# Cross-attention block on one core: the context turned by 32x32 blocks on the vector engine, its loads cut into column quarters

## The chip, the core and the metric

The kernel runs on 1 core of a Trainium2 chip. The metric is device microseconds (us) of one execution. A core has a matrix engine (PE, with its weight loads shown apart as PEld), a vector engine (DVE), a scalar engine (ACT), GpSimd (POOL) and a sync engine (SP) that only issues DMAs here; all engines run their own instruction streams in order and meet at semaphores.

## The reference, cut to what matters

The whole is one transformer layer: cross-attention of 32 batches of 32 queries onto 32 contexts of 257 rows, a self-mixing stage, and a top-2 mixture of experts. The change lies in the cross-attention alone:

```python
q = query @ Wq                       # [32, 32, 1024], 32 heads of 32
k = key @ Wk                         # key = value = context, [32, 257, 1024]; 8 KV heads of 32
v = value @ Wv
scores = einsum('bhqd,bhkd->bhqk', q, repeat(k, 4)) * 32 ** -0.5
out = einsum('bhqk,bhkd->bhqd', softmax(scores), repeat(v, 4))
x = x + out.reshape(b, 32, 1024) @ Wo
```

Products run in fp32 accuracy as three passes over a high part and a low part of each operand (high x high, high x low, low x high; the constant `PASSES`). The high part of a tile is a rounded copy, made by ACT, the low part is tile minus high part.

## The kernel before, in words

`attend` first makes all queries (lines 797 to 833 on PE) and then walks the 32 contexts in a software pipeline of 34 steps `b`, each of 8 slots `s` (loops at lines 477, 629 and 847, one on each of ACT, DVE and PE). In step `b`:

- PE projects keys and values of context `b` and, in slots 6 and 7, the first half of the keys of context `b+1` (`project`, line 733): 12 matmuls a slot over `cT`, the turned context with its high and low part, and `wkv`.
- Each slot also does one of the 8 KV heads of context `b-1`: a score matmul (line 856), the negated row maximum on DVE (line 635), the exponential on ACT (line 487), the normalization of the head before on DVE (lines 625, 627), a turn of the probabilities on PE (`turn_prob`, line 761) and a copy of the turned tile by DVE or ACT (`copy_turned`, line 269; `turned_by_scalar` says who). Slot 2 holds the 48 small products with the values of context `b-2` (`times_values`).
- The keys must get from their projected layout into a layout with high and low parts stacked over the partitions (`kcat`). That goes through DRAM, on the SP queue: ACT makes `kT` high and DVE `kT` low in slot 2 (lines 493, 650), SP stores each part to `k_scratch` (line 337, 258 KB each) and, when a part has landed, loads it back with two DMAs (line 343), so four DMAs of 258 KB, each into one group of 32 partitions. The first score matmul of step `b+1` waits for all four (line 853).
- GpSimd issues the loads of the queries (`qcat`, four DMAs of 128 KB, line 382) once the last score of context `b-2` is done, and places the last keys (line 391).

The context itself: `cx` holds two contexts, each 128 partitions x 2 rows x 1024 columns, loaded as one DMA of 128 runs of 8 KB (`context_rows`, line 145; line 319). PE turns it by 16 transposes of 128x128 (`turn_context`, line 703, quarters `m` of 4 transposes each in slots 1, 3, 5 and 7) into PSUM banks 0 and 1; ACT makes the high part out of PSUM (`context_high`, line 438) and DVE the low part (`context_low`, line 566), 512 columns each, four times a context.

The order of SP's work in the loop of line 324 is written out by hand: for each `b`, first `load_context(b)`, which loads context `b+2` once context `b` has been turned (line 318; that was over during step `b-1`), then the two stores of the keys of `b`, then the four loads of `kcat`:

```python
for b in range(B):
    ...
    load_context(b)                               # waits cT_done >= 4b+4, loads b+2
    sp.wait_ge(klast_ready, 2 * b + 2)
    for part, ready in enumerate((kT_h_ready, kT_l_ready)):
        sp.wait_ge(ready, b + 1)
        sp.dma_start(k_dram[part, par], ...)
    ...
    for part in range(2):
        sp.wait_ge(k_stored[part], 16 * b + 16)
        for c in (part, part + 2):
            sp.dma_start(kcat[par][c * DH:(c + 1) * DH, ...], ...)
```

Of the kernel before, what the change touches and what calls it, by code (L numbers as in the profile page):

```python
# [12 lines left out]
ALU = mybir.AluOpType  # L13
# [22 lines left out]
PASSES = ((0, 0), (0, 1), (1, 0))  # L36

# [17 lines left out]
class Shared:  # L55

    def __init__(self, nc, ctx):
        sb = lambda *a: ctx.enter_context(nc.sbuf_tensor(*a))
        self.sem = sem = lambda n: ctx.enter_context(nc.semaphore(n))  # L60
        self.ident = sb("ident", [P, P], F32)
        self.base = base = nc.sbuf_base
        sb("shared_map", [P, 4 * SLOT + 4 * D], F32)
        self.at = lambda name, offset, shape, dtype=F32: nc.alloc_sbuf_tensor_at(name, shape, dtype, offset=base + offset)
        self.wkv = [self.at("wkv_" + part, HIGH1 + i * SLOT_BYTES // 2, [P, KC, 2 * KV], F32R) for i, part in enumerate("hl")]
        self.cx = self.at("cx", STAGE, [P, 2, 2, D])
# [15 lines left out]
        self.cx_loaded = [sem("cx_loaded0"), sem("cx_loaded1")]  # L82
# [62 lines left out]
def context_rows(context, b):  # L145
    return context[b:b + 1, 0:2 * P, :].rearrange("o (p a) n -> p (o a n)", a=2)
# [12 lines left out]
def turned_by_scalar(a):  # L159
    return (1, 3, 4, 6, 7) if a == B - 1 else (1, 4, 7)  # L160
# [12 lines left out]
def attend(nc, sh, x, wq, wk, wv, wo, context, q_dram, k_dram, vlast_dram):  # L173
# [4 lines left out]
    with ExitStack() as ctx:  # L178
# [27 lines left out]
        cl = sh.at("cl", extra + 48 * KB, [B, D])  # L206
        cT = [sh.at("cT_" + part, LOW0 + i * half, [P, 2, KC, 2 * P], F32R) for i, part in enumerate("hl")]
# [21 lines left out]
        cT_ps, k_ps, v_ps, s_ps = banks[0:2], banks[2], banks[3], banks[4:6]  # L229
# [21 lines left out]
        cT_done, cT_h_ready, cT_l_ready = sem("cT_done"), sem("cT_h_ready"), sem("cT_l_ready")  # L251
# [24 lines left out]
        def _(sp):  # L276
# [10 lines left out]

            load_x(0)
# [5 lines left out]
            sp.dma_start(cl[:, :], context[:, 2 * P, :]).then_inc(cl_loaded, 16)  # L294
            for n, w in enumerate((wk, wv)):
                sp.dma_start(wkv_raw[:, :, n * KV:(n + 1) * KV], w.rearrange("(c p) n -> p c n", p=P)).then_inc(wkv_loaded[n], 16)
# [10 lines left out]
            for b in range(2):  # L307
                sp.dma_start(cx[:, b, :, :].rearrange("p a n -> p (a n)"), context_rows(context, b)).then_inc(cx_loaded[b], 16)
# [6 lines left out]

            def load_context(b):
                if b + 2 < B:
                    sp.wait_ge(cT_done, 4 * b + 4)
                    sp.dma_start(cx[:, b % 2, :, :].rearrange("p a n -> p (a n)"), context_rows(context, b + 2)).then_inc(cx_loaded[b % 2], 16)
# [4 lines left out]
            for b in range(B):  # L324
# [8 lines left out]
                load_context(b)  # L333
# [16 lines left out]
            sp.wait_ge(cT_done, 4 * B)  # L350
# [4 lines left out]
        def _(pool):  # L355
# [43 lines left out]

            place_last_keys(0)  # L400
            load_qcat(0)
            for b in range(1, B):
                place_last_keys(b)
                load_vl(b - 1)
                load_qcat(b)
            load_vl(B - 1)

        @block.scalar
        def _(act):
# [14 lines left out]
            def wkv_high(*chunks):  # L424
                for n in range(2):
                    act.wait_ge(wkv_loaded[n], 16)
                for c in chunks:
                    act.activation(wkv[0][:, c, :], wkv_raw[:, c, :], ACT.Copy).then_inc(wkv_h_ready, 1)
# [9 lines left out]
            def context_high(b, m):  # L438
                if b >= 2:
                    act.wait_ge(v_done, b - 1)  # L440
                act.wait_ge(cT_done, 4 * b + m + 1)
                act.activation(cT[0][:, b % 2, 2 * m:2 * m + 2, :].rearrange("p a n -> p (a n)"), cT_ps[m % 2][:, :], ACT.Copy).then_inc(cT_h_ready, 1)  # L442
# [29 lines left out]
            for m in range(4):  # L472
                context_high(0, m)
            context_high(1, 0)
            act.wait_ge(pads_ready, 4)

            for b in range(STEPS):
                project, next_one, heads, rest = stage(b)
                par = b % 2
                for s in range(NG):  # L480
                    if next_one and s in (2, 4, 6):
                        context_high(b + 1, s // 2)
                    if s == 0 and 1 <= b and next_one:
                        context_high(b + 1, 0)
# [34 lines left out]
                    if (b, s) == (B - 2, 7):  # L519
                        act.wait_ge(cT_done, 4 * B)  # L520
                        act.activation(sh.ot_first[0][:, :, :], oT[:, 0, :, :], ACT.Copy).then_inc(sh.ot_h_ready, 1)
# [5 lines left out]
        def _(dve):  # L527
# [38 lines left out]
            def context_low(b, m):  # L566
                dve.wait_ge(cT_h_ready, 4 * b + m + 1)
                high = cT[0][:, b % 2, 2 * m:2 * m + 2, :].rearrange("p a n -> p (a n)").bitcast(F32)
                dve.tensor_tensor(cT[1][:, b % 2, 2 * m:2 * m + 2, :].rearrange("p a n -> p (a n)"), cT_ps[m % 2][:, :],
                                  high, ALU.subtract).then_inc(cT_l_ready, 1)  # L570
# [47 lines left out]
            for m in range(4):  # L618
                context_low(0, m)
            context_low(1, 0)  # L620
# [8 lines left out]
            for b in range(STEPS):  # L629
                project, next_one, heads, rest = stage(b)  # L630
                par = b % 2
                for s in range(NG):
# [3 lines left out]
                    if next_one and s in (2, 4, 6):  # L636
                        context_low(b + 1, s // 2)
                    if s == 0 and 1 <= b and next_one:
                        context_low(b + 1, 0)
# [27 lines left out]
        def _(pe):  # L667
# [35 lines left out]
            def turn_context(b, m):  # L703
                if m == 0:
                    pe.wait_ge(cx_loaded[b % 2], 16 * (b // 2) + 16)
                if 4 * b + m >= 2:
                    pe.wait_ge(cT_l_ready, 4 * b + m - 1)
                for k in range(2 * m, 2 * m + 2):
                    for a in range(2):
                        n = (k % 2) * 2 + a  # L710
                        o = pe.transpose(cT_ps[m % 2][:, n * P:(n + 1) * P], cx[:, b % 2, a, k * P:(k + 1) * P], ident[:, :])  # L711
                o.then_inc(cT_done, 1)

# [19 lines left out]
            def project(b, s, first):  # L733

                if s < 2 and b < B:
                    keys(b, s + 2, first)
                elif 2 <= s < 6 and b < B:
                    if s == 2 and first and b >= 1:
                        pe.wait_ge(v_copied, b)
                    values(b, s - 2, first)  # L740
                elif s >= 6 and b + 1 < B:
                    if first:
                        pe.wait_ge(cT_l_ready, 4 * (b + 1) + 2 * (s - 6) + 2)
                        if s == 6 and b >= 0:
                            pe.wait_ge(kT_l_ready, b + 1)
                    keys(b + 1, s - 6, first)

            def first_product(k):

                if k == 0:  # L750
                    pe.wait_ge(sh.ot_l_ready, 1)
                    pe.wait_ge(cT_l_ready, 4 * B)
# [63 lines left out]
            pe.wait_ge(cl_loaded, 16)  # L816
# [6 lines left out]
            for n in range(2):  # L823
                pe.wait_ge(wkv_loaded[n], 16)
# [10 lines left out]
            for m in range(4):  # L835
                turn_context(0, m)
            pe.wait_ge(q_l_ready, 8 * NQ)
            pe.wait_ge(wkv_l_ready, KC)
            pe.wait_ge(cT_l_ready, 2)
            for first in (True, False):  # L840
                keys(0, 0, first)
            pe.wait_ge(cT_l_ready, 4)
            turn_context(1, 0)
# [3 lines left out]
            for b in range(STEPS):  # L847
                project_on, next_one, heads, rest = stage(b)
                for s in range(NG):
# [948 lines left out]
```

## Time and profile before

| | us |
|---|---|
| median of 3 runs | 1073.28 (1070.55 to 1075.49) |
| span of the profiled execution, first to last instruction | 1067.7 |
| PE busy in the span | 1043.5 |
| DVE busy | 634.3 |
| ACT busy | 477.1 |
| POOL busy | 238.8 |

The profiled execution shows its span; no time of its own besides it is listed, and the median of the runs lies 5.6 us above that span. Times of the trace count from the first instruction. A row of a timeline gives start, duration, engine, line, operation, output <- inputs; the bracket says how long the engine had been idle and what ended that. A row of the groups by line gives the count, the busy time, the mean of one in ns, and the idle time just before. "SPq" is SP's queue: its duration is that of the issue, and the landing is told apart. PEclk is the clock granted to PE, as a share of full speed.

### The profile page before, as it was taken

To read this page: it belongs to the slowest core of one execution; us is meant where nothing else is said; L and a number is where in the kernel's file an instruction comes from. 1 tells how busy PE (TensorE), PEld (TensorE's weight loads), DVE (VectorE), ACT (ScalarE), POOL (GpSimd) and SP (SyncE) were. 2 spreads that over 40 slices of the span, in tenths; PEclk is the share of its full clock that TensorE was granted. 3 is DMA by queue.
4 is the path that set the end of the run, shared out by engine and by line. 5 is a ranking of instruction groups with operands and counts; after the bars stand their busy time and mean duration, and the time that the engine had idled before them with its cause. 6 is when DMAs were issued, how large, how long until landed. Compare 5 with 4: busy or idle time off the path is not lost.

```text
span 1067.7 us, 25475 instructions
## 1 busy us (share of the span) xinstructions
PE 1043.5 (98%) x9059; PEld 955.9 (90%) x9060; DVE 634.3 (59%) x1665; ACT 477.1 (45%) x1129; POOL 238.8 (22%) x413
## 2 busy tenths in 40 slices
PE   9999999999999999999999999799999899999996
PEld 9999999999999999999999999677777688888885
DVE  6641266666666666666666667768888444454220
ACT  4321255555555555545555556532325154554331
POOL 2000212121212121212121211045354323222332
PEclk9999999999999999999999999999999999999998
DMA  9424577565656666565657666365438697577332
GB/s 340 148 80 143 185 244 205 161 198 168 192 171 188 179 181 181 179 184 175 189 172 199 227 170 196 104 225 97 105 92 250 150 338 235 145 257 248 81 77 38
DMA packets 78572, 189.47 MB, mean 177 GB/s; under 512 B 16480, under 2 KB 27104, under 8 KB 74368
## 3 DMA queue, kind: packets, MB, share of 16 engines
q1 hardware_dynamic: 64096, 154.15, 46.5%
q0 software_dynamic: 14368, 33.88, 13.1%
q8 instruction: 69, 1.13, 0.5%
q14 instruction: 39, 0.32, 0.1%
HBM read 148.66 MB, written 44.56 MB: 181 GB/s over the span
## 4 chain that ended last, share of the span: by engine, by line
PE 92%; DMA 2%; DVE 2%; issue 1%; POOL 1%; ACT 0%; POOLq 0%; SPq 0%; DVEq 0%; ACTq 0%
PE bank L1751 18%; PE bank L728 17%; PE bank L719 17%; PE bank L680 9%; PE bank L1589 8%; PE bank L767 6%; PE bank L711 5%; PE bank L786 4%; PE bank L856 3%; PE bank L1657 1%; DMA out_x<-x 1%; PE bank L1623 1%; PE bank L756 1%; PE bank L1666 1%; PE bank L1601 1%
## 5 line engine op out<-in xcount | busy, mean ns | idle before, releaser
L487 ACT ACTIVATE prob<-bank,nmax 128x257 f32<-128x257 f32 x256 | 121.8, 476 | 237.8 <-DVE nmax L635 237.8
L635 DVE TENSOR_REDUCE nmax<-bank 128x1 f32<-128x257 f32 x256 | 108.8, 425 | 153.9 <-PE bank L856 153.8
L728 PE MATMUL bank<-wkv_h,cT_h 128*128 128x256 f32 x512 | 154.5, 302 | 0.0
L719 PE MATMUL bank<-cT_h,wkv_h 128*128 128x256 f32 x512 | 154.3, 301 | 0.0
L728 PE MATMUL bank<-wkv_h,cT_l 128*128 128x256 f32 x512 | 144.6, 282 | 0.0
L719 PE MATMUL bank<-cT_h,wkv_l 128*128 128x256 f32 x512 | 144.3, 282 | 0.0
L728 PE MATMUL bank<-wkv_l,cT_h 128*128 128x256 f32 x512 | 144.1, 282 | 0.0
L719 PE MATMUL bank<-cT_l,wkv_h 128*128 128x256 f32 x512 | 144.0, 281 | 0.0
L382 POOL DMA_DIRECT2D qcat<-q_scratch x128 | 70.2, 555 | 271.5 <-PE bank L856 268.4
L1751 PE MATMUL bank<-w_h,rows_h 128*128 x272 | 108.7, 400 | 0.0
L1751 PE MATMUL bank<-w_l,rows_h 128*128 x272 | 107.3, 394 | 0.0
L1751 PE MATMUL bank<-w_h,rows_l 128*128 x272 | 107.3, 394 | 0.0
L767 PE MATMUL bank<-ident,prob 128*128 128x128 f32 x512 | 99.6, 276 | 3.6 <-DVE pT L273 1.9
L1484 DVE TENSOR_TENSOR rows_l<-bank,rows_h 128x512 fp32r<-128x512 f32 x42 | 26.9, 682 | 121.5 <-ACT rows_h L1280 121.5
L627 DVE TENSOR_SCALAR prob<-prob,rsums 128x257 f32<-128x257 f32 x256 | 92.0, 359 | 9.1
L728 PEld LDWEIGHTS bank<-wkv_h,cT_h 128*128 128x128 f32 x512 | 97.3, 190 | 0.0
L719 PEld LDWEIGHTS bank<-cT_l,wkv_h 128*128 128x128 f32 x512 | 97.2, 190 | 0.0
L728 PEld LDWEIGHTS bank<-wkv_l,cT_h 128*128 128x128 f32 x512 | 97.2, 190 | 0.0
L719 PEld LDWEIGHTS bank<-cT_h,wkv_h 128*128 128x128 f32 x512 | 96.9, 189 | 0.0
L719 PEld LDWEIGHTS bank<-cT_h,wkv_l 128*128 128x128 f32 x512 | 96.8, 189 | 0.0
L728 PEld LDWEIGHTS bank<-wkv_h,cT_l 128*128 128x128 f32 x512 | 96.7, 189 | 0.0
L442 ACT ACTIVATE cT_h<-bank 128x512 fp32r<-128x512 f32 x128 | 76.6, 599 | 36.9 <-PE bank L711 36.9
(223 smaller groups left out, 2387.2 us busy)
## 6 DMA issues: line engine op xcount, KB each, us to landing
kcat<-k_scratch SPq DMA_DIRECT2D x128, 258.0 KB, 4.2
cx<-in_context SPq DMA_DIRECT2D x32, 1024.0 KB, 7.1
raw<-in_expert_w SPq DMA_DIRECT2D x48, 512.0 KB, 7.0
qcat<-q_scratch POOLq DMA_DIRECT2D x128, 128.0 KB, 3.1
k_scratch<-kT_h SPq DMA_DIRECT2D x32, 258.0 KB, 2.4
k_scratch<-kT_l SPq DMA_DIRECT2D x32, 258.0 KB, 2.6
x_in<-in_x SPq DMA_DIRECT2D x16, 512.0 KB, 7.5
expert_raw<-in_expert_w SPq DMA_DIRECT2D x16, 512.0 KB, 7.7
```

What stands on the lines that cost most here:

```text
L382: pool.dma_start(qcat[c * DH:(c + 1) * DH, par, :, :].rearrange("d (g j) n -> d g (j n)", g=4).bitcast(F32), q_dram[c // 2, b].rearrange(" ...
L442: act.activation(cT[0][:, b % 2, 2 * m:2 * m + 2, :].rearrange("p a n -> p (a n)"), cT_ps[m % 2][:, :], ACT.Copy).then_inc(cT_h_ready, 1)
L487: act.activation(prob[1 - par][:, s, 0:SK], s_ps[s % 2][:, 0:SK], ACT.Exp, bias=nmax[:, 1 - par, s:s + 1], accum_out=sums[:, 1 - par, s:s ...
L627: dve.tensor_scalar(prob[a % 2][:, i, 0:SK], prob[a % 2][:, i, 0:SK], rsums[:, i:i + 1], None, ALU.mult).then_inc(prob_ready, 1)
L635: dve.reduce_max(nmax[:, 1 - par, s:s + 1], s_ps[s % 2][:, 0:SK], AXX, negate=True).then_inc(max_done, 1)
L680: o = pe.matmul(q_ps(UNITS * g + u)[:, m % 2 * GT:(m % 2 + 1) * GT], wq_s[w][:, k, m * P:(m + 1) * P], xT[g % 2][t][:, k, :], start=(m % 2 ...
L711: o = pe.transpose(cT_ps[m % 2][:, n * P:(n + 1) * P], cx[:, b % 2, a, k * P:(k + 1) * P], ident[:, :])
L719: o = pe.matmul(k_ps[:, j * 256:(j + 1) * 256], wkv[w][:, k, j * P:(j + 1) * P], cT[t][:, b % 2, k, :], start=(j == 0 and k == 0 and n == ...
L728: o = pe.matmul(v_ps[:, a * KV:(a + 1) * KV], cT[t][:, b % 2, k, a * P:(a + 1) * P], wkv[w][:, k, KV:2 * KV], start=(a == 0 and k == 0 and ...
L767: o = pe.transpose(turn_ps[:, c * P:(c + 1) * P], prob[a % 2][:, i, c * P:(c + 1) * P], ident[:, :])
L1589: o = pe.matmul(o_ps[h][:, :], ot[a][:, t % 2, k, :], wo_s[b][k][:, h * 512:(h + 1) * 512], start=(k == 0 and m == 0), stop=(k == KC - 1 a ...
L1751: o = pe.matmul(y_ps[par][h][:, :], gT[a][:, par, k * P:(k + 1) * P], w[b][:, bass.ds(slot_at + (k * D + h * 512), 512)], start=(k == 0 an ...
```

## The change

The context is loaded as four DMAs of 32 partitions each: partitions 32i to 32i+31 get column quarter i (256 columns) of all 256 rows, 8 rows to a partition, in runs of 1 KB. DVE turns it with two `transpose` instructions a context (slots 0 and 2 of the step before its use), each over 128 partitions x 1024 elements, which turn every 32x32 block in its place; the sequence of rows and of the contracted columns comes out permuted, and the weights `wk`, `wv` and the last context rows are loaded in the same permutation (four DMAs each in place of one). The turned context `cxT` lies in SBUF. ACT makes the high part in two instructions of 128x1024 (slots 1 and 3), DVE the low part of chunks 0 to 3 (slot 3), GpSimd that of chunks 4 to 7. The 16 PE transposes a context are gone, and with them the use of two PSUM banks. `cx` holds one context in place of two, so the load of context `b+2` now waits until DVE has turned context `b+1`, which is in step `b`. ACT copies 5 of the 8 turned probability tiles instead of 3.

```diff
-        self.cx = self.at("cx", STAGE, [P, 2, 2, D])
+        self.cx = self.at("cx", STAGE, [P, P * 2 // BLK, QD])
...
-def context_rows(context, b):
-    return context[b:b + 1, 0:2 * P, :].rearrange("o (p a) n -> p (o a n)", a=2)
+def context_rows(context, b, i):
+
+    return context[b, 0:2 * P, i * QD:(i + 1) * QD].rearrange("(t a) n -> t a n", t=BLK)
+
+
+def quadrant(i):
+    return slice(i * BLK, (i + 1) * BLK)
+
+
+def weight_rows(w, i):
+
+    return w[i * QD:(i + 1) * QD, :].rearrange("(c d) n -> d c n", d=BLK)
...
 def turned_by_scalar(a):
-    return (1, 3, 4, 6, 7) if a == B - 1 else (1, 4, 7)
+    return (1, 3, 4, 6, 7)
...
+        cxT = sh.at("cxT", STAGE + 8 * KB, [P, KC, 2 * P])
...
+            def load_context(b):
+                if b >= 1:
+                    sp.wait_ge(cxT_ready, 2 * b)
+                for i in range(QU):
+                    sp.dma_start(cx[quadrant(i), :, :], context_rows(context, b, i)).then_inc(cx_loaded, 16)
+
...
-            sp.dma_start(cl[:, :], context[:, 2 * P, :]).then_inc(cl_loaded, 16)
+            for i in range(QU):
+                sp.dma_start(cl[:, :].rearrange("b (k i d) -> b k i d", i=QU, d=BLK)[:, :, i, :],
+                             context[:, 2 * P, i * QD:(i + 1) * QD].rearrange("b (k d) -> b k d", d=BLK)).then_inc(cl_loaded, 16)
             for n, w in enumerate((wk, wv)):
-                sp.dma_start(wkv_raw[:, :, n * KV:(n + 1) * KV], w.rearrange("(c p) n -> p c n", p=P)).then_inc(wkv_loaded[n], 16)
+                for i in range(QU):
+                    sp.dma_start(wkv_raw[quadrant(i), :, n * KV:(n + 1) * KV], weight_rows(w, i)).then_inc(wkv_loaded[n], 16)
...
-            for b in range(2):
-                sp.dma_start(cx[:, b, :, :].rearrange("p a n -> p (a n)"), context_rows(context, b)).then_inc(cx_loaded[b], 16)
+            load_context(0)
...
             store_q(2)
-
-            def load_context(b):
-                if b + 2 < B:
-                    sp.wait_ge(cT_done, 4 * b + 4)
-                    sp.dma_start(cx[:, b % 2, :, :].rearrange("p a n -> p (a n)"), context_rows(context, b + 2)).then_inc(cx_loaded[b % 2], 16)
+            load_context(1)
...
-                load_context(b)
+                if b + 2 < B:
+                    load_context(b + 2)
                 sp.wait_ge(klast_ready, 2 * b + 2)
...
+            def context_low(b):
+                pool.wait_ge(cT_h_ready, 2 * b + 2)
+                pool.tensor_tensor(cT[1][:, b % 2, 4:KC, :], cxT[:, 4:KC, :], cT[0][:, b % 2, 4:KC, :].bitcast(F32), ALU.subtract).then_inc(cT_l_ready[1], 1)
+
             place_last_keys(0)
+            context_low(0)
             load_qcat(0)
+            context_low(1)
             for b in range(1, B):
                 place_last_keys(b)
                 load_vl(b - 1)
                 load_qcat(b)
+                if b + 1 < B:
+                    context_low(b + 1)
...
-            def context_high(b, m):
+            def context_high(b, h):
                 if b >= 2:
                     act.wait_ge(v_done, b - 1)
-                act.wait_ge(cT_done, 4 * b + m + 1)
-                act.activation(cT[0][:, b % 2, 2 * m:2 * m + 2, :].rearrange("p a n -> p (a n)"), cT_ps[m % 2][:, :], ACT.Copy).then_inc(cT_h_ready, 1)
+                act.wait_ge(cxT_ready, 2 * b + h + 1)
+                act.activation(cT[0][:, b % 2, 4 * h:4 * h + 4, :], cxT[:, 4 * h:4 * h + 4, :], ACT.Copy).then_inc(cT_h_ready, 1)
...
-                    if next_one and s in (2, 4, 6):
+                    if next_one and s in (1, 3):
                         context_high(b + 1, s // 2)
-                    if s == 0 and 1 <= b and next_one:
-                        context_high(b + 1, 0)
...
+            def turn_context(b, h):
+
+                if h == 0:
+                    dve.wait_ge(cx_loaded, 16 * QU * (b + 1))
+                if b >= 1:
+                    dve.wait_ge(cT_l_ready[h], b)
+                dve.transpose(cxT[:, 4 * h:4 * h + 4, :].rearrange("p k (a t) -> p a k t", t=BLK),
+                              cx[:, :, h * QD // 2:(h + 1) * QD // 2].rearrange("p a (k d) -> p a k d", d=BLK)).then_inc(cxT_ready, 1)
+
+            def context_low(b):
+                dve.wait_ge(cT_h_ready, 2 * b + 1)
+                dve.tensor_tensor(cT[1][:, b % 2, 0:4, :], cxT[:, 0:4, :], cT[0][:, b % 2, 0:4, :].bitcast(F32), ALU.subtract).then_inc(cT_l_ready[0], 1)
...
-                    if next_one and s in (2, 4, 6):
-                        context_low(b + 1, s // 2)
-                    if s == 0 and 1 <= b and next_one:
-                        context_low(b + 1, 0)
+                    if next_one and s in (0, 2):
+                        turn_context(b + 1, s // 2)
+                    if next_one and s == 3:
+                        context_low(b + 1)
...
-                        pe.wait_ge(cT_l_ready, 4 * (b + 1) + 2 * (s - 6) + 2)
+                        pe.wait_ge(cT_l_ready[s - 6], b + 2)
...
-                    if s in (1, 3, 5) and next_one:
-                        turn_context(b + 1, s // 2 + 1)
-                    if s == 7 and b + 2 < B:
-                        turn_context(b + 2, 0)
```

## Rows read from the trace of the kernel before

**Rows 1.** The page: the span, and the chain that ended last, by line.

```profile
span 1067.7 us, 25475 instructions
...
PE bank L1751 18%; PE bank L728 17%; PE bank L719 17%; PE bank L680 9%; PE bank L1589 8%; PE bank L767 6%; PE bank L711 5%; PE bank L786 4%; PE bank L856 3%; PE bank L1657 1%; DMA out_x<-x 1%; PE bank L1623 1%; PE bank L756 1%; PE bank L1666 1%; PE bank L1601 1%
```

**Rows 2.** Windows, one steady step: length, busy of PE to POOL, PEclk, DMA.

```profile
347.66:365.26 17.60, 17.60 (x189) 17.25 (x193) 11.77 (x35) 9.20 (x28) 3.02 (x7) 1.00 0.62 181
```

**Rows 3.** Timeline of SP's queue in the same step.

```profile
348.57 0.34 SPq L337 DMA_DIRECT2D k_scratch<-kT_h  x1
...
351.00 1.75 SPq L343 DMA_DIRECT2D kcat<-k_scratch  x4
355.69 0.35 SPq L319 DMA_DIRECT2D cx<-in_context  x1
```

**Rows 4.** Line 343, its four DMAs issued from 351.00 to 352.31.

```profile
DMA to landing us min/median/max: 3.2/4.3/5.3
```

**Rows 5.** Timeline of PE at the start of step 32.

```profile
677.50 0.36 PE L856 MATMUL bank<-kcat,qcat 128*128 128x258 f32 x1 [2.70 <-issue]
```

**Rows 6.** Groups by line: operations that the change removes, adds or resembles.

```profile
L569 DVE TENSOR_TENSOR cT_l<-bank,cT_h 128x512 fp32r<-128x512 f32 x128 | 87.0, 681 | 10.1 <-ACT cT_h L442 10.1
L711 PE MATMUL bank<-ident,cx 128*128 128x128 f32 x512 | 76.7, 273 | 1.2 <-DVE cT_l L569 1.2
...
L1565 DVE TENSOR_TENSOR w_l<-raw,w_h 128x1024 f32 x48 | 55.7, 1222 | 17.3 <-ACT w_h L1328 17.3
...
L1130 POOL TENSOR_TENSOR x<-x,y 128x512 f32<-128x512 f32 x16 | 21.2, 1345 | 0.4
...
L518 ACT ACTIVATE wo_h<-wo_raw 128x1024 fp32r<-128x1024 f32 x8 | 8.4, 1055 | 0.0
...
L1372 DVE TENSOR_SCALAR y<-x,mean_var,rstd 128x1024 f32<-128x1024 f32 x8 | 6.5, 813 | 7.7 <-POOL rstd L1115 7.7
...
L1456 DVE STREAM_TRANSPOSE probT<-prob 32x32 f32<-32x32 f32 x32 | 6.5, 203 | 4.4 <-ACT prob L1259 4.1
```

**Rows 7.** Timeline of PE: first score of a step, context turn, third score.

```profile
360.18 0.28 PE L856 MATMUL bank<-kcat,qcat 128*128 128x258 f32 x1
...
363.10 0.60 PE L711 MATMUL bank<-ident,cx 128*128 128x128 f32 x4
...
364.25 0.28 PE L856 MATMUL bank<-kcat,qcat 128*128 128x258 f32 x1
```

**Rows 8.** Timeline of DVE: the maximum of that third score.

```profile
364.58 0.43 DVE L635 TENSOR_REDUCE nmax<-bank 128x1 f32<-128x257 f32 x1 [1.43 <-PE bank L856]
```

**Rows 9.** Line 337, the two key stores issued at 348.57 and 349.32.

```profile
DMA to landing us min/median/max: 2.4/2.4/2.4
```

**Rows 10.** Line 337, the two stores at 138.4 and 139.0, behind a context load.

```profile
DMA to landing us min/median/max: 4.1/4.1/4.1
```

**Rows 11.** Line 319, the context load issued at 355.69.

```profile
DMA to landing us min/median/max: 4.9/4.9/4.9
```

**Rows 12.** Line 319, the context load issued at 373.27, beside the qcat loads.

```profile
DMA to landing us min/median/max: 7.8/7.8/7.8
```

**Rows 13.** Timelines of DVE and PE, from the queries into the first steps.

```profile
114.24 0.68 DVE L569 TENSOR_TENSOR cT_l<-bank,cT_h 128x512 fp32r<-128x512 f32 x1
...
132.85 0.36 PE L856 MATMUL bank<-kcat,qcat 128*128 128x258 f32 x1
```

**Rows 14.** Timelines of DVE and POOL where both read SBUF.

```profile
700.56 1.22 DVE L1348 TENSOR_TENSOR rows_l<-oT,rows_h 128x1024 fp32r<-128x1024 f32 x1
...
700.73 3.44 POOL L1130 TENSOR_TENSOR x<-x,y 128x512 f32<-128x512 f32 x2
...
714.57 2.55 POOL L1130 TENSOR_TENSOR x<-x,y 128x512 f32<-128x512 f32 x2
```

**Rows 15.** Windows after the last matmul (columns as in group 2).

```profile
1059.40:1062.00 2.60, 0.00 (x0) 0.00 (x0) 0.00 (x0) 0.69 (x1) 1.00 (x1) 1.00 0.01 3
1062.00:1067.60 5.60, 0.00 (x0) 0.00 (x0) 0.00 (x0) 0.00 (x0) 0.63 (x1) 0.51 0.56 85
```

More of the change, by code:

```diff
@@ L36 @@
 PASSES = ((0, 0), (0, 1), (1, 0))
+QU, BLK = 4, 32
+QD = D // QU
 SLOT = KC * D
@@ L81, in __init__ @@
         self.block = ctx.enter_context(nc.Block(no_gpsimd_drain=True))
-        self.cx_loaded = [sem("cx_loaded0"), sem("cx_loaded1")]
+        self.cx_loaded = sem("cx_loaded")
 def wait_apart(eng, sem, value, passed):
@@ L228, in attend @@
         clT_ps, klT_ps, kvl_ps = banks[0][:, 0:KC * B], banks[0][:, KC * B:KC * B + 2 * B], banks[1][:, 0:P]
-        cT_ps, k_ps, v_ps, s_ps = banks[0:2], banks[2], banks[3], banks[4:6]
+        k_ps, v_ps, s_ps = banks[2], banks[3], banks[4:6]
         turn_ps, last_ps = banks[6][:, 0:2 * P], banks[6][0:NG, 2 * P:3 * P]
@@ L250, in attend @@
         wo_h_ready, wo_l_ready = sem("wo_h_ready"), sem("wo_l_ready")
-        cT_done, cT_h_ready, cT_l_ready = sem("cT_done"), sem("cT_h_ready"), sem("cT_l_ready")
+        cxT_ready, cT_h_ready, cT_l_ready = sem("cxT_ready"), sem("cT_h_ready"), [sem("cT_l_ready0"), sem("cT_l_ready1")]
         k_done, kT_h_ready, kT_l_ready, klast_ready = sem("k_done"), sem("kT_h_ready"), sem("kT_l_ready"), sem("klast_ready")
@@ L349, in _ @@
             load_wo(KC - 1)
-            sp.wait_ge(cT_done, 4 * B)
+            sp.wait_ge(cxT_ready, 2 * B)
             for t in range(2):
@@ L425, in wkv_high @@
                 for n in range(2):
-                    act.wait_ge(wkv_loaded[n], 16)
+                    act.wait_ge(wkv_loaded[n], 16 * QU)
                 for c in chunks:
@@ L471, in _ @@
             q_high(3, 2, 3)
-            for m in range(4):
-                context_high(0, m)
-            context_high(1, 0)
+            for h in range(2):
+                context_high(0, h)
             act.wait_ge(pads_ready, 4)
@@ L519, in _ @@
                     if (b, s) == (B - 2, 7):
-                        act.wait_ge(cT_done, 4 * B)
+                        for h in range(2):
+                            act.wait_ge(cT_l_ready[h], B)
                         act.activation(sh.ot_first[0][:, :, :], oT[:, 0, :, :], ACT.Copy).then_inc(sh.ot_h_ready, 1)
@@ L564, in q_low @@
                                                  op0=ALU.mult, op1=ALU.subtract).then_inc(q_l_ready, 1)
[L566 to L570, printed above, removed]
+            def turn_context(b, h):
[8 more added lines that the diff above has]
+                dve.tensor_tensor(cT[1][:, b % 2, 0:4, :], cxT[:, 0:4, :], cT[0][:, b % 2, 0:4, :].bitcast(F32), ALU.subtract).then_inc(cT_l_ready[0], 1)
             statistics(0)
@@ L617, in _ @@
             q_low(3, 2, 3)
-            for m in range(4):
-                context_low(0, m)
-            context_low(1, 0)
+            for h in range(2):
+                turn_context(0, h)
+            context_low(0)
             def normalize(a, i):
@@ L701, in queries @@
                             q_part(g, m, k)
[L703 to L712, printed above, removed]
             def keys(b, quarter, first):
@@ L751, in first_product @@
                     pe.wait_ge(sh.ot_l_ready, 1)
-                    pe.wait_ge(cT_l_ready, 4 * B)
                 pe.wait_ge(wo_l_ready, k + 1)
@@ L815, in _ @@
             queries(2, 2, 3)
-            pe.wait_ge(cl_loaded, 16)
+            pe.wait_ge(cl_loaded, 16 * QU)
             pe.wait_ge(xT_l_ready, 2 * NT)
@@ L823, in _ @@
             for n in range(2):
-                pe.wait_ge(wkv_loaded[n], 16)
+                pe.wait_ge(wkv_loaded[n], 16 * QU)
             for k in range(KC):
@@ L834, in _ @@
             pe.wait_ge(kl_l_ready, 1)
-            for m in range(4):
-                turn_context(0, m)
             pe.wait_ge(q_l_ready, 8 * NQ)
             pe.wait_ge(wkv_l_ready, KC)
-            pe.wait_ge(cT_l_ready, 2)
+            pe.wait_ge(cT_l_ready[0], 1)
             for first in (True, False):
                 keys(0, 0, first)
-            pe.wait_ge(cT_l_ready, 4)
-            turn_context(1, 0)
+            pe.wait_ge(cT_l_ready[1], 1)
             for first in (True, False):
```

## The prediction

> **What bounds the kernel now.** I read the page first. By its chain [rows 1] the end is set almost throughout by PE, one matmul line after another, and the context turns, L711, hold 5% of the span. The windows then say what a step looks like: in a steady one [rows 2] PE is busy for all of 17.60 us at the full clock, DVE for 11.77, ACT 9.20, POOL 3.02. So PE is the bound, and any time removed from PE is gained until something else takes more than what is left. The candidate is the way of the keys through DRAM. SP's queue in the same step [rows 3] shows the order: store of the high keys at 348.57, four kcat loads from 351.00 (1.75 us for the four issues), and only then the context load at 355.69. The last kcat part, issued at 352.31, lands 5.3 us later [rows 4], at 357.6, or 6.6 us after the first issue; the first score that needs it runs at 360.18. That leaves 2.6 us of slack. Where PE has less to do, in step 32, that slack is gone and PE idles 2.70 us before the same score [rows 5]. An order of SP that delays the key stores by more than 2.6 us will therefore be seen.
>
> **What leaves PE.** 5% of 1067.7 us over 512 turns [rows 1, 6] is 0.104 us each (the mean of 273 ns in the groups is the length of one, overlapped by others). 16 per context make 1.67 us, so a step would be 15.93 us by PE alone. Over 32 contexts that is worth 53 us, the most this change can gain.
>
> **What DVE, ACT and GpSimd get.** DVE loses four lows of 681 ns and gets two turns of 128x1024 and a low of 1222 [rows 6]. The turn at this size isn't in the trace. The 32x32 turn takes 203 ns, the 1222 row is of the right size, with two inputs, and the 813 row of the right size with one: the lower bound is 0.81; the upper is 32 blocks for each group of 32 partitions at 203 ns, 6.5 us. I take 1.24, next to the row of equal size (203 ns holds 32 columns; at about 1.04 ns each, from 1222 less an overhead of some 0.16, 1024 columns come to 1.07, and the rest of 203 is 0.17). DVE: -2.72 + 2.48 + 1.22 - two turn copies handed to ACT, near 11.8 as now. ACT gets those copies and makes high parts in two of 1055 ns, some 0.5 us more, below 10. GpSimd gets a low of 128x1024: two of 1345 ns, 2.7, making 5.7. None nears 15.93, so on these engines no term appears. Loading `cl`, `wk` and `wv` in four DMAs each costs nothing: they are issued during the queries, which fill PE until long after; uncovered they would cost a few issues of 0.4 us. GpSimd's low stands behind load_qcat(b), whose wait ends with the last score of the step before, hence not late. The removed PE wait on four parts becomes two of the same kind.
>
> **What moves on SP.** This is the term that counts. `cx` holds one context, so load_context(b+2) now waits until DVE has turned context b+1, in slot 2 of step b. It stands in SP's order before the key stores of b, and these before the kcat loads. Everything that step b+1's first score needs is queued behind that wait. I count from step b's first score as zero.
> - The third score comes 364.25 - 360.18 = 4.07 later [rows 7], less one quarter of turns, 0.42: 3.65. DVE's maximum starts 0.33 after it and takes 0.43 [rows 8]: 4.41. Turn 1.24: 5.65; SP issues at 5.7.
> - The load is four DMAs of 256 KB, each into one group of 32 partitions. kcat's four are of that size and shape and took 6.6 us [rows 4], so 12.3 with the issue; the bounds are the old single load, 4.9 alone [rows 11] and 7.8 beside the qcat loads [rows 12].
> - The high keys are ready by then (they are made in slot 2), so their store is issued behind the fourth load, but its packets queue behind 1 MB. Stores land in 2.4 us alone [rows 9], in 4.1 behind a context load [rows 10]. A load of 1024 KB needs 4.9 and a store of 258 KB 2.4, so 766 KB are worth 2.5 us, and the store's own 258 KB take 0.84 when they follow: landed at 13.1. Bounds: nothing is held (first rival), or 2.4 whole, 14.7.
> - kcat: 6.6 from first issue to last landing: 19.7. Now they run into qcat, which start near the step's end. A context load loses 7.8 - 4.9 = 2.9 to them; kcat's rate, at most 258 KB in 1.13 us by its landings, is about half of it, and its last parts overlap little: I take 0.3, bounds 0 and 2.9.
>
> A period of 20.0 us against 17.60: PE, at 15.93, would idle 4.1 us before L856 in each step. 29 periods have a context load in front of their keys: 29 x 2.4 = 69.6 us.
>
> **Start and end.** DVE is free at 114.24 and the first score ran at 132.85 [rows 13]. Two turns after that, 116.6; high 1.06, GpSimd's low 2.7, about 120.4. Context 1 is issued at 116.65, lands at 123.2, is turned by 125.7; context 2's load then holds the stores of keys 0: landed 133.0, kcat 139.6. That is +6.7. In two later steps no load is left, and each gains 1.67: -3.3.
>
> **Sum.** 69.6 + 6.7 - 3.3 = 73.0 on 1067.7: 1140.7. The median of the runs stands 5.6 above that span, so 1146 us. The forecast's own range is 1125 to 1195: by the 0.81 us turn 12 less, a landing of 7.8 in place of 6.6 adds 35, qcat to the full up to 75 more, which I hold unlikely together.
>
> **Rivals.**
> - *The queue does not hold the stores* (the other side). If 16 engines take the store's packets as soon as it is issued, high keys go at 5.7 + 1.75 = 7.45, land at 9.85, kcat at 16.5. Period 16.5, 29 x -1.1 = -31.9, start +3.6, end -3.3: 1042 us. It decides if the store lands within 2.4 us of its issue, and gains as long as the period stays under 17.6. For: the DMA share in a step is only 0.62 [rows 2]. Against: 4.1 instead of 2.4 behind a load [rows 10]. 0.08.
> - *The load is as fast as the old one*: 4.9 in place of 6.6, the period 18.35: 29 x 0.75 = 21.8, start +3.4, end -3.3: 1095. For: four DMAs together reach all partitions. Against: kcat's four do so too. 0.12.
> - *DVE and GpSimd lock each other.* The pair of POOL operations took 3.44 us where a DVE subtraction of two SBUF inputs had begun 0.17 earlier, 2.55 without [rows 14]. The new lows are such operations on both engines. If GpSimd's comes first (6.8 to 9.4) and holds DVE's, that ends at 9.4 + 1.22 + a normalization of 0.5, 11.1, where PE needs the probabilities at 9.5: 15.93 + 1.6 = 17.5 a step, 1071. It shows only where the keys are not the later; otherwise it lies under the 4.1 us of idle time. 0.06. The Trainium skill, same page, section "Who interferes with whom", has DVE operations with two SBUF inputs contend with a GpSimd one that reads SBUF, the issue order deciding who blocks; the row shows GpSimd blocked, no row the reverse.
> - *The clock falls in the new gaps.* After the last matmul the granted clock was still 1.00 over 2.6 us and 0.51 in the next 5.6 [rows 15]. 4.1 us of idle time each step could bring that about; the 3.65 us to the third score then take twice that, and the period is up to 23.6. In half the steps: 1199; in all: 1252. For: PE now has idle time in nearly every step. Against: every gap follows 16 us of full work, and after 2.70 us of idle time the score still took its 0.36 [rows 5]. 0.22.
>
> **How the numbers follow.** Forecast 0.52, rivals 0.08, 0.12, 0.06, 0.22. Half a per cent, 5.4 us, is about what a measurement of this kernel can tell from no change. Faster by more: the first rival, 0.08. Same: the lock, 0.06. Slower: all others, 0.86. The range takes in the second rival and the clock in up to two thirds of the steps: 1090 to 1215; left out are the first and third rivals and the worst of the clock, about 0.2.
>
> **What would show it.** In the changed profile: PE idle by about 4 us before L856's first score of a step, ended by a kcat load; in SP's order four context issues some 5.7 us after that score, then the store; line 337 landing late; the turn near 1.24 us in the groups, and PEclk at 1.00. Periods under 17 us with a store landing in 2.4 would prove it wrong, as would a turn of several us, which would put DVE at the bound, and a clock near 0.5 at the head of the steps. If the keys' chain is right and PE still waits elsewhere, the wait named in front of L856 tells.

## The result: 1269.7 us, 1.186 times the time before, and the profile after

The changed kernel takes 1269.68 us (median of 4 runs, 1268.68 to 1279.43) against 1073.83 of the kernel before (now 4 runs); the ratio is 1.186, with an interval of 1.181 to 1.191. The forecast was 1146, its range ended at 1215: the side was right, the size not. The profiled execution spans 1267.7 us, 200.0 more than before.

The page of the changed kernel: the span, PEclk over the 40 slices, and the chain by engine.

```profile
span 1267.7 us, 24433 instructions
...
PEclk9998887887888897897898888889999999999999
...
PE 73%; issue 12%; DVE 10%; DMA 2%; POOL 1%; SPq 0%; ACT 0%; POOLq 0%; DVEq 0%; ACTq 0%
```

The chain now holds 12% of "issue" and 10% of DVE, and in the loop PE's clock is no longer full. One step shows why. Windows of the step from 360.26 to 384.45, which stands for the others (columns as in [rows 2]): the gap ahead of it, its first 3.3 us, the rest up to the next gap, that gap, and the whole.

```profile
355.00:360.20 5.20, 0.05 (x1) 0.00 (x0) 0.00 (x0) 0.00 (x0) 0.89 (x2) 0.70 0.89 213
360.26:363.55 3.29, 3.29 (x15) 3.29 (x16) 1.98 (x4) 1.51 (x4) 0.00 (x0) 0.50 0.02 5
363.55:379.00 15.45, 14.44 (x156) 13.86 (x154) 11.29 (x27) 8.21 (x24) 5.26 (x7) 0.99 0.48 127
379.00:384.40 5.40, 0.19 (x2) 0.00 (x0) 0.01 (x1) 0.00 (x0) 1.05 (x2) 1.00 0.95 225
360.26:384.45 24.19, 17.91 (x169) 17.17 (x170) 13.27 (x31) 9.72 (x27) 6.31 (x8) 0.92 0.52 132
```

24.19 us in place of 17.60. PE stands still for over 5 us before this step and before the next (4.8 in the mean of steps 2 to 28) while the DMA engines are nearly full (0.89, 0.95), and it then runs its first 3.3 us at 0.50, that is at 1.2 GHz, the lower of its two levels. Its scores in that step, from PE's timeline (L872 is the L856 of before):

```profile
360.26 0.56 PE L872 MATMUL bank<-kcat,qcat 128*128 128x258 f32 x1 [5.21 <-issue]
363.60 0.42 PE L872 MATMUL bank<-kcat,qcat 128*128 128x258 f32 x1
365.63 0.29 PE L872 MATMUL bank<-kcat,qcat 128*128 128x258 f32 x1
```

The third comes 5.37 us after the first, where [rows 7] had 4.07 with a context turn among it. Then SP's queue in the same step, to be held against [rows 3]:

```profile
367.56 2.52 SPq L305 DMA_DIRECT2D cx<-in_context  x4
370.18 0.54 SPq L355 DMA_DIRECT2D k_scratch<-kT_h  x1
370.77 0.43 SPq L355 DMA_DIRECT2D k_scratch<-kT_l  x1
376.67 1.74 SPq L361 DMA_DIRECT2D kcat<-k_scratch  x4
```

and the landing of the same DMAs: context quarters (L305), key stores (L355), kcat (L361).

```profile
DMA to landing us min/median/max: 3.7/4.8/5.7
...
DMA to landing us min/median/max: 6.0/6.2/6.4
...
DMA to landing us min/median/max: 2.9/4.4/6.4
```

The order is the forecast's: context load, store, kcat. The stores, which took 2.4 us [rows 9], take 6.0 and 6.4, and the last part of kcat, issued at 377.98, lands 6.4 later, just ahead of the next first score at 384.45. Last, the groups of the new operations:

```profile
L601 DVE TENSOR_TENSOR cT_l<-cxT,cT_h 128x1024 fp32r<-128x1024 f32 x32 | 81.3, 2542 | 0.0
L596 DVE STREAM_TRANSPOSE cxT<-cx 128x1024 f32<-128x1024 f32 x64 | 78.8, 1234 | 6.2 <-DMA cx<-in_context 6.2
L420 POOL TENSOR_TENSOR cT_l<-cxT,cT_h 128x1024 fp32r<-128x1024 f32 x32 | 77.4, 2418 | 395.3 <-ACT cT_h L468 395.3
```

and the two low parts of this step, from the timelines of POOL and DVE:

```profile
368.77 2.40 POOL L420 TENSOR_TENSOR cT_l<-cxT,cT_h 128x1024 fp32r<-128x1024 f32 x1 [12.87 <-ACT cT_h L468]
...
369.66 2.58 DVE L601 TENSOR_TENSOR cT_l<-cxT,cT_h 128x1024 fp32r<-128x1024 f32 x1
```

The turn takes 1234 ns, as forecast (1.24). DVE's low takes 2.54 us for the work of 1222 ns [rows 6]: it starts 0.89 us after GpSimd's and ends 1.07 after that has ended.

### The profile page after: what moved, and what is told of

The parts are those of the page before. It is cut to its first block, busy times and chain, and to the rows that moved or that the text cites. A ratio compares the mean times of both kernels' runs of the same rounds, so it can differ in the third digit from the quotient of the medians.

```text
span 1267.7 us, 24433 instructions
## 1 busy us (share of the span) xinstructions
PE 1062.9 (84%) x8547; PEld 963.5 (76%) x8548; DVE 682.1 (54%) x1571; ACT 493.5 (39%) x1127; POOL 343.0 (27%) x445
## 3 DMA queue, kind: packets, MB, share of 16 engines
q0 software_dynamic: 14368, 33.88, 11.8%
## 4 chain that ended last, share of the span: by engine, by line
PE 73%; issue 12%; DVE 10%; DMA 2%; POOL 1%; SPq 0%; ACT 0%; POOLq 0%; DVEq 0%; ACTq 0%
PE bank L739 17%; PE bank L1763 15%; PE bank L748 9%; PE bank L711 7%; PE bank L1601 6%; DVE cT_l L601 6%; PE bank L786 5%; PE bank L805 4%; PE bank L872 3%; PE bank L1669 1%; PE bank L1678 1%; DVE nmax L666 1%; DVE prob L658 1%; PE bank L1635 1%; PE bank L775 1%
## 5 line engine op out<-in xcount | busy, mean ns | idle before, releaser
L872 PE MATMUL bank<-kcat,qcat 128*128 128x258 f32 x256 | 83.8, 327 | 147.0 <-issue 137.9
L420 POOL TENSOR_TENSOR cT_l<-cxT,cT_h 128x1024 fp32r<-128x1024 f32 x32 | 77.4, 2418 | 395.3 <-ACT cT_h L468 395.3
L739 PE MATMUL bank<-cT_h,wkv_h 128*128 128x256 f32 x512 | 179.0, 350 | 5.1 <-DVE cT_l L601 5.1
L872 PEld LDWEIGHTS bank<-kcat,qcat 128*128 128x128 f32 x256 | 55.1, 215 | 152.9 <-issue 152.7
L739 PE MATMUL bank<-cT_l,wkv_h 128*128 128x256 f32 x512 | 165.9, 324 | 0.0
L739 PE MATMUL bank<-cT_h,wkv_l 128*128 128x256 f32 x512 | 164.9, 322 | 0.0
L739 PEld LDWEIGHTS bank<-cT_h,wkv_h 128*128 128x128 f32 x512 | 122.4, 239 | 6.6 <-issue 5.2
L739 PEld LDWEIGHTS bank<-cT_l,wkv_h 128*128 128x128 f32 x512 | 121.2, 237 | 0.0
L739 PEld LDWEIGHTS bank<-cT_h,wkv_l 128*128 128x128 f32 x512 | 119.7, 234 | 0.0
L786 PEld LDWEIGHTS bank<-ident,prob 128*128 128x128 f32 x512 | 64.8, 150 | 49.9 <-DVE prob L658 47.7
```

The costliest lines, as they stand in the source:

```text
L420: pool.tensor_tensor(cT[1][:, b % 2, 4:KC, :], cxT[:, 4:KC, :], cT[0][:, b % 2, 4:KC, :].bitcast(F32), ALU.subtract).then_inc(cT_l_ready[1 ...
L739: o = pe.matmul(k_ps[:, j * 256:(j + 1) * 256], wkv[w][:, k, j * P:(j + 1) * P], cT[t][:, b % 2, k, :], start=(j == 0 and k == 0 and n == ...
L786: o = pe.transpose(turn_ps[:, c * P:(c + 1) * P], prob[a % 2][:, i, c * P:(c + 1) * P], ident[:, :])
L872: pe.matmul(s_ps[s % 2][:, 0:SKP], qcat[:, (b - 1) % 2, cat_index(s), :], kcat[(b - 1) % 2][:, cat_index(s), :], start=True, stop=True).th ...
```

## The experiments

The table gives means over steps 2 to 28 in us, worked out from the timelines: the step; the third score after the first; the context load's first issue after the first score; from that issue until the high keys have landed (a dash: the load is no longer issued just ahead of them); from kcat's first issue to its last landing. Last the time of the first score of step 31, where the attention's loop ends in all but name (658.60 in the kernel before). Each row is one profiled run; that of the last row took 1035.5 us, 4.9 above the median of its kernel, that of "one DMA, 1 KB runs" 1164.0, 7.3 below.

```
run                       step   3rd   cx issue  to keys  kcat   step 31
forecast                 20.0    3.65    5.7       7.4     6.9
changed kernel           24.04   5.70    7.62      8.81    7.46   860.58
keys first               19.50   6.04   12.71       -      6.94   723.61
two contexts             17.10   3.69   10.36       -      7.01   653.02
PE kept busy             21.93   3.72    5.65      8.53    7.48   799.12
low parts on DVE         25.30   5.74    7.67      8.72    8.75   895.31
the same, qcat later     23.83   5.98    7.90      9.34    6.44   852.54
one DMA, 8 KB runs       20.91   4.63    6.55      7.42    6.78   765.09
one DMA, 1 KB runs       21.34   4.90    6.83      7.65    6.71   775.81
four DMAs, 8 KB runs     21.96   5.00    6.92      8.08    6.81   797.07
one DMA, PE busy         19.97   3.77    5.69      7.40    6.66   736.18
two contexts, low DVE    16.01   3.66   10.56       -      7.13   620.44
two contexts, low POOL   16.12   3.72   10.68       -      6.95   626.15
```

**Keys first.** The call of `load_context(b + 2)` moves behind the kcat loads of `b`; nothing else changes.

> Only the place of the context load in SP's order is changed: behind the kcat loads instead of ahead of the key stores. Theory (the keys wait behind the context load, and the half clock follows from the gap): the high keys' store lands about 2.5 us after its issue again (5.6 to 6.2 in the changed kernel), kcat lands at about 15 us of the step, L872 no longer waits, the clock returns to 1.00, and a step takes what PE needs, 15.9 us, plus up to 1.4 us that DVE's low waits for GpSimd's: 17.2; the context lands at about 17, just when DVE wants it. Time 1269.7 - 30 x (24.0 - 17.3) = about 1070 us. Rival (the lock of DVE and GpSimd, or the load in quarters, is the cause): the steps stay at 23 to 24 us, 1250 to 1270 us.

1138.8 us, ratio to before 1.064 (1.060 to 1.068). Two thirds of the loss are gone with one call moved, but not all. The load now stands behind kcat and lands 9.8 us after its first issue, where it took 7.5 in the changed kernel; with one buffer, DVE waits for it at the head of the next step, here in DVE's timeline:

```profile
298.80 1.25 DVE L596 STREAM_TRANSPOSE cxT<-cx 128x1024 f32<-128x1024 f32 x1 [1.52 <-DMA cx<-in_context]
```

The turns come late, the next load waits for them, and the step closes on itself at 19.5 us. The expectation had the load land in time, and that was the miss.

**Two contexts.** SP's order stays as in the change; `cx` holds two contexts again (the second in the space of the third chunk of `wo`, which is then loaded in step 30), so that the wait is for a turn that is long over.

```diff
-                    sp.wait_ge(cxT_ready, 2 * b)
+                    sp.wait_ge(cxT_ready, 2 * b - 2)
...
-                    sp.dma_start(cx[quadrant(i), :, :], context_rows(context, b, i)).then_inc(cx_loaded, 16)
+                    sp.dma_start(cx[b % 2][quadrant(i), :, :], context_rows(context, b, i)).then_inc(cx_loaded[b % 2], 16)
```

> Order as in the changed kernel, but cx holds two contexts again, so that the load waits for a turn that is long over. Theory: as with the order changed, since the load is then issued at about 10 us of the step, behind kcat, and has a whole step more to land: steps of 17.2 us, about 1065 us, and not slower than the run with the order changed. If only the order and not the wait counted, 1270. Rival (lock or quarters): 1250 to 1270.

1063.9 us, ratio 0.993 (0.990 to 0.996): the whole loss is gone, with the load in quarters, the DVE turns and GpSimd's low parts all in place. Windows of one step:

```profile
259.71:276.74 17.03, 16.02 (x171) 15.46 (x170) 13.18 (x31) 9.54 (x27) 6.31 (x9) 1.00 0.87 193
```

The clock is at 1.00, and PE stands still for 1.0 us of the step. So the whole loss hangs on the load's wait for a turn of its own step; that it waits ahead of the keys accounts for two thirds of it, since with the keys first the wait alone still costs some 65 us.

**PE kept busy.** At the end of each step that waits for its keys, 40 transposes into a bank that nobody reads.

```diff
+                    if s == NG - 1 and 1 <= b < B - 2:
+                        for _ in range(40):
+                            pe.transpose(banks[0][:, 0:P], ident[:, :], ident[:, :])
```

> 40 needless transposes of 128x128 on PE (about 4.3 us) at the end of each step that waits for its keys, into a bank that nobody reads; all else as in the changed kernel. Theory that the half clock at the head of the step is a term of its own (third score at 5.7 us after the first instead of 3.65): PE stays at 1.00, the third score comes at 3.65, context load, store and kcat move up by 2.0 us, the step is 22.0 us: 1269.7 - 29 x 2.0 = about 1210 us. Rival (the slow head costs nothing, since the DMAs set the end): 1270 us. If the turns come late instead because DVE is behind: third score stays at 5.7, 1270 us.

1208.9 us, ratio 1.130 (1.128 to 1.133). More work on PE makes the kernel 61 us faster. Windows of a step's first 3.7 us:

```profile
342.00:345.70 3.70, 3.70 (x31) 3.68 (x32) 2.74 (x7) 2.53 (x7) 0.00 (x0) 1.00 0.01 3
```

The third score is back at 3.7 and everything behind it moves up: the half clock lies on the chain, since the turn that frees `cx` hangs on the third score.

**Low parts on DVE.** GpSimd's `context_low` goes; DVE makes the two low parts in slots 3 and 5.

> GpSimd's low parts are made by DVE (slots 3 and 5), so that no operation of GpSimd on two SBUF tiles is beside DVE's. Theory (keys first): DVE's low takes 1.22 us instead of 2.5, PE's wait of about 1 us for prob in slot 4 goes, but this lies under the wait for the keys: 1270 us within 6. Rival (the lock is a cause of its own): 1.35 us less in each of 30 steps, about 1230 us.

1307.2 us, ratio 1.221 (1.215 to 1.226): 37 us slower, which neither theory had. DVE's low is 1216 ns, as expected, so the lock is real; but the scores of a step are then done 1.2 us sooner, and GpSimd issues the qcat loads at the last score (16.8 us after the first in place of 17.9, means over the same steps). Timelines of SP and POOL in one step:

```profile
387.39 1.75 SPq L361 DMA_DIRECT2D kcat<-k_scratch  x4
...
387.58 2.19 POOL L400 DMA_DIRECT2D qcat<-q_scratch  x4 [7.71 <-PE bank L866]
```

Line 361 of that step:

```profile
DMA to landing us min/median/max: 3.1/4.9/7.0
```

kcat and qcat now start together, and kcat takes 8.75 us in place of 7.46. The next run tests this reading.

**The same, with qcat later.** On top of it, the wait before the qcat loads is for three more scores.

```diff
-                    pool.wait_ge(s_done, NG * (b - 1))
+                    pool.wait_ge(s_done, NG * (b - 1) + 3)
```

> The changed kernel with the low parts on DVE (the run of 1307 us) and GpSimd's qcat loads issued three scores later, in the next step, away from kcat. Theory: removing the lock made that run slower because the last score, and with it the qcat loads, came 1.5 us sooner, on top of the kcat loads: kcat took 8.8 us from first issue to last landing instead of 7.4. With qcat later it takes 6.6 to 7.0, the step falls from 25.2 to about 23.2 us, the time to 1240 to 1255 us. Rival (the longer kcat has another cause): 1300 to 1310 us.

1264.8 us, ratio 1.184 (1.182 to 1.186). The time lies above the expected 1240 to 1255. kcat falls to 6.44 us, as it should; the step only to 23.83, since qcat now runs beside the context load and the keys land 9.34 us after it in place of 8.72. The collision is shown, and moving it costs some of the gain.

**The form of the load.** Three kernels load the same 1 MB in other forms, at the place of the change; what lands is not in the layout of the turn, so the attention works on other values. Their total times don't compare to the digit, since other values route other tokens (18 indirect stores to the output in place of 20); the column "step 31" does. First one DMA of 128 partitions in 8 KB runs:

> The context load is one DMA of 128 partitions in runs of 8 KB, as before the change, at its new place in the order; what lands is not in the layout that the turn wants, so the attention is computed from other values, in the same time. Theory (the four quarters cost 2.5 us of SP's issue and land later): the store is issued 0.4 us after the load instead of 2.7, the load lands 4.9 to 5.5 us after its issue instead of 7.4, the high keys land 1 to 2 us sooner after it than the 8.7 of the changed kernel, the step is 22 to 23 us, 1210 to 1240 us. If the keys wait for 1 MB of packets whatever their shape, 1265 to 1275 us. A gain of over 100 us would say that the quarters, not the order, were the cause.

1156.2 us, ratio 1.084 (1.077 to 1.091), and 95.5 us less at step 31: much more than I had expected. The keys land 7.42 us after the load's issue in place of 8.81, and that shortens the gap so far that only some steps begin at half clock, which gives another 1.07. The length of the gap alone does not tell which steps: in that run the granted clock stayed at 1.00 over the 3.3 us after an idle time of 3.34 (score at 368.48) and was 0.64 after one of 2.05 (at 410.22). The sentence on 100 us was too simple: with two contexts the quarters cost nothing that shows, so they are no cause by themselves; but while the keys wait behind them each us of theirs counts, and more than once. The last number of these DMA issue rows is the median us to landing, first of the kernel with one DMA in 8 KB runs:

```profile
cx<-in_context SPq DMA_DIRECT2D x32, 1024.0 KB, 5.9
...
k_scratch<-kT_h SPq DMA_DIRECT2D x32, 258.0 KB, 6.8
```

and of the kernel with four DMAs in 8 KB runs, told of below, where the last of four is issued some 1.3 us after the first:

```profile
cx<-in_context SPq DMA_DIRECT2D x128, 256.0 KB, 4.5
...
k_scratch<-kT_h SPq DMA_DIRECT2D x32, 258.0 KB, 6.0
```

Then four DMAs of 32 partitions with 8 KB runs, and one of 128 partitions with 1 KB runs.

> The changed kernel with its four context DMAs of 32 partitions each, but each partition's 8 KB in one run instead of eight of 1 KB (other values in the attention, the same amount of work in it). Of what the quarters cost, this keeps the groups of 32 partitions and the four issues and drops the short runs. If the groups are the cost: the step stays at 23.5 to 24 us, the last first-score of the loop near 860 us as in the changed kernel, the high keys landed 8.8 us after the load's issue. If the short runs are: as with one DMA of 128 partitions, a step of 20.9 to 21.5 us, that score near 765 to 780 us, 7.4 us from issue to landed keys.

> The changed kernel with one context DMA over all 128 partitions, but each partition's 8 KB in eight runs of 1 KB that lie 128 KB apart (other values in the attention, the same amount of work in it). It drops the groups of 32 partitions and three issues and keeps the short runs. If the short runs are what the quarters cost: a step of 23.5 to 24 us, the last first-score of the loop near 860 us. If the groups are: 20.9 us a step, that score near 765 us. In between, about half each: both count.

1192.8 us, ratio 1.118 (1.112 to 1.124), and 1171.3, ratio 1.096 (1.093 to 1.099). Both count. From the load's issue to the landed keys, the groups, their four issues included, cost 0.66 us with long runs and 1.16 with short ones; short runs cost 0.73 in four DMAs. Their 0.23 in one DMA is not clear of chance: two runs with the same load, the changed kernel and PE kept busy, differ by 0.28. Whether the groups cost by the issues or by the partitions stays open.

**One DMA, PE kept busy** (22 transposes a step) puts the two together.

> The changed kernel with the load as one DMA of 128 partitions (other values, same amount of work in the attention) and 22 needless transposes on PE, some 2.4 us, at the end of each step that waits for its keys. Theory (the forecast was too short by the half clock, 2.0 us a step, by the load in quarters, 1.4, and by the qcat loads on top of kcat, 0.7, and by nothing else): with the first two gone, and qcat issued 2.8 us behind kcat as in the run with one DMA, the step is the forecast's 20.0 us (third score at 3.7, context load issued at 5.7, high keys landed at 13.1, kcat 6.9 us more), and the time 1156 - 29 x 0.9 = about 1130 us. If something else is in the step, it stays above 20.5 us, over 1145 us.

1129.6 us, ratio 1.055 (1.050 to 1.059), the step 19.97, and term by term as forecast: third score at 3.77, load issued at 5.69, keys landed 7.40 later, the next score 6.87 after that. The forecast's step of 20.0 is what the chain gives with the load's form and the clock as I had assumed them.

**Two contexts without the lock.** The low parts on DVE (slots 3 and 5), or both on GpSimd, on top of the two contexts.

> Two contexts in cx and the low parts on DVE alone (slots 3 and 5). Theory: with the keys out of the way the lock of DVE and GpSimd is what the step of 17.03 us has over PE's 15.93, so it falls to about 16.0 us and the time to 1063.9 - 30 x 1.0 = about 1034 us, though the same edit cost 37 us where the keys were late. Rival (the remaining 1.1 us is not the lock): 1060 to 1068 us. If kcat, which lands at 14.4 to 15.9 us of the step, is next: 1040 to 1050.

> Two contexts in cx and both low parts on GpSimd, so that DVE has no operation on two SBUF tiles in the loop. Theory: GpSimd's take 2.4 us each, end at about 9.2 us of the step, 1.4 before PE wants them; the step is about 16.0 us and the time about 1034 us, as with DVE alone. If GpSimd's second low, or the last keys that it places behind it, are late: 1040 to 1060 us.

1030.3 us, ratio 0.964 (0.962 to 0.965), and 1030.6, the same ratio. One step of the first:

```profile
316.22:332.02 15.80, 15.80 (x172) 15.45 (x171) 12.87 (x32) 9.48 (x27) 3.01 (x8) 1.00 0.79 194
```

PE is busy throughout again, as in [rows 2], with 15.80 us for what took 17.60. The edit that cost 37 us with the keys late gains 34 with the keys out of the way. Both kernels are faster than the one before and the changed one.

## Why the prediction was wrong in size and right in place

Of the span's +200.0 us (forecast 73.0), 10.5 come before the first score (143.33 against 132.85; forecast 6.7), 187.8 in the 29 steps that the forecast gave 69.6, 1.7 behind them (forecast -3.3). The profiled run's own time lies 1.6 above its span, where the forecast added 5.6 for the median. A step is 4.04 us longer than the forecast's 20.0, in three terms.

- **The clock: 1.92 us, and the step that failed.** The sum had the third score 3.65 us after the first, at full clock in every step. I gave "the clock falls in the new gaps" 0.22, against it that "every gap follows 16 us of full work" and that one gap of 2.70 had done no harm [rows 5], which one row cannot settle. PE's idle times of 3.3 to 6.7 us brought the granted clock down: in 21 of the 27 steps of the table the second score came 3.3 us after the first, in the others 2.1 to 3.2, against 1.77 in step 31, which has no gap before it. The price in that rival was an upper bound: twice 3.65 is 7.30, and 5.70 is the mean. That its 1252 for all steps was the text's nearest number is luck: it put 3.65 us a step on the clock, and the next two terms, which it did not have, make up the difference. "PE kept busy" shows that it is a term of its own: 2.11 us of the step and 61 of the time go with it.
- **The load in quarters: 1.41 us.** "kcat's four are of that size and shape and took 6.6 us" failed: they are of that size, but take 1.75 us to issue where the quarters take 2.5, and the quarters land after 7.5. The keys are there 8.81 after the load's issue; I had 7.4, which is what one DMA in long runs gives (7.42). The runs with and without the groups show 0.7 to 1.2 for them, issues included; short runs make up the rest. By the prediction's estimate from the Trainium skill, page "SBUF — State Buffer", section "Door 1", the period would have been 0.3 longer, which is less than the groups cost here.
- **qcat upon kcat: 0.71 us.** I took 6.9 from the keys' landing to the next score; it is 7.61. The later the keys, the nearer their loads come to qcat: kcat takes 6.8, 7.5 and 8.8 us where qcat is issued about 2.8, 1.4 and 0.3 us behind it (one DMA, changed kernel, low parts on DVE).

These three feed one another: with one DMA the load's 1.4 us took 1.07 of the clock's term and 0.7 of qcat's with it. So either of the first two put right brings the time into the range: 1208.9 us with PE kept busy, 1156.2 with one DMA.

Right were the wait and its place (load_context ahead of the stores, in slot 2), the turn's 1.24 us (to the digit by luck, since its bounds were 0.81 and 6.5), that ACT, DVE and GpSimd bound nothing by their sums (though DVE has 13.3 us in the step shown, not 11.8, by its longer low part), and the start's sign (+6.7 forecast). The two last steps were not 1.67 shorter: step 30 took 20.82 us against 17.14, since its head was still at half clock and PE then waited 1.67 us for probabilities, behind a low part on DVE of 3.25; its keys had landed 3.6 ahead of the next score. Step 31 took 16.60 against 18.90, 2.30 less.

Of the rivals, "the queue does not hold the stores" is refuted by landings of 6.0 and 6.4 us. "The load is as fast as the old one", 4.9 us, is refuted too: the quarters take 7.5, and even the old form takes 6.0 in the new place. "DVE and GpSimd lock each other" is true and was hidden, as the text said; it did more, since it held back the last score and qcat with it, and so kept qcat's loads off kcat's. By the Trainium skill, same page, section "Who interferes with whom", issue order decides who blocks. The trace agrees, both ways: no row before showed DVE blocked, here it is, by some 1.35 us in nearly every step; and in context 1, where DVE began first, GpSimd's low part took 3.09 us.

## What to carry to other kernels

When a buffer is halved, look for what stands behind its load in the same queue: the wait moves into the current step, and everything behind it moves with it and stands behind the load's 1 MB as well. Where a forecast leaves the matrix engine idle in every step, price the clock into the likeliest case, not beside it, for the slow head lies on the very chain that made the gap. And take the time of a DMA from rows with the same runs and the same number of issues.

## What was not expected of the hardware

DVE's subtraction of two SBUF tiles, begun 0.89 us after GpSimd's, took 2.58 us in place of 1.22, and GpSimd's 2.40, as in the run where DVE has no such operation (2.39). In the steps where DVE began only 0.22 to 0.62 us behind, it took 3.25 to 2.87, and it ended 1.1 us after GpSimd's each time: the later one stood still until the earlier had ended. For context 1, the second, the order was the other way, and GpSimd stood still:

```profile
127.47 1.22 DVE L601 TENSOR_TENSOR cT_l<-cxT,cT_h 128x1024 fp32r<-128x1024 f32 x1
...
127.86 3.09 POOL L420 TENSOR_TENSOR cT_l<-cxT,cT_h 128x1024 fp32r<-128x1024 f32 x1 [5.37 <-ACT cT_h L468]
```

Removing that stall made the kernel 37 us slower, because it moved a transfer onto another. And 40 needless matrix operations in each of 29 steps made it 61 us faster.
